# Row-wise prologue, one softmax for two tiles, and weight turns spread over the next logits, in a two-direction graph-attention kernel

**Profile.** The page is one execution under the profiler, slowest core; times in us unless marked ns, Lnnn a source line. Parts: engine busy times, 40 slices in busy tenths (PEclk is TensorE's granted clock), DMA queues, the critical chain, the costliest instruction groups (busy, mean ns, idle before and its releaser), DMA issues.

```text
span 353.5 us, 6813 instructions
## 1 busy us (share of the span) xinstructions
PE 329.2 (93%) x2684; PEld 303.0 (86%) x2684; DVE 271.3 (77%) x476; ACT 130.3 (37%) x251; POOL 88.4 (25%) x76
## 2 busy tenths in 40 slices
PE   6999899899999999999999999999999999999934
PEld 6999789659898989899999999999999898989832
DVE  2754383666899699969996999699969996988481
ACT  3120061416262626252626261625253525252311
POOL 4950000431025203420442043205220622020000
PEclk9995599999999999999999999999999999999985
DMA  6994420003341334313431345034503450301011
GB/s 214 403 387 179 180 103 0 3 16 122 106 178 59 121 116 167 121 59 121 164 139 43 121 162 173 6 121 163 178 2 121 162 180 3 119 2 61 0 59 61
DMA packets 15985, 41.48 MB, mean 117 GB/s; under 512 B 2481, under 2 KB 2641, under 8 KB 15954
## 3 DMA queue, kind: packets, MB, share of 16 engines
q1 hardware_dynamic: 15954, 41.05, 32.4%
HBM read 32.48 MB, written 8.39 MB: 116 GB/s over the span
## 4 chain that ended last, share of the span: by engine, by line
DVE 48%; PE 39%; issue 8%; ACT 2%; DMA 1%; SPq 1%; DVEq 0%; ACTq 0%
PE sP L256 17%; PE lgP L256 16%; DVE den L610 6%; DVE area_c L625 5%; DVE area_a L589 5%; DVE cap L565 5%; DVE mx L596 5%; DVE vb L544 4%; DVE sl L580 4%; DVE area_a L614 3%; DVE area_a L598 3%; PE trP L311 3%; DVE rden L612 3%; PE trP L256 3%; DVE vb L540 2%
## 5 line engine op out<-in xcount | busy, mean ns | idle before, releaser
L256 PE MATMUL sP<-xh,w_hi 128*128 128x256 f32 x256 | 74.8, 292 | 0.4 <-DVE w_lo L632 0.4
L256 PE MATMUL sP<-xl,w_hi 128*128 128x256 f32 x256 | 73.4, 287 | 0.0
L256 PE MATMUL sP<-xh,w_lo 128*128 128x256 f32 x256 | 73.3, 286 | 0.0
L256 PE MATMUL lgP<-t_hi,sh 128*128 128x320 f32 x256 | 63.9, 331 | 6.7 <-DVE area_a L589 4.9
L758 POOL TENSOR_TENSOR xl<-area_b,xh 128x1024 fp32r<-128x1024 f32 x10 | 24.1, 2411 | 151.0 <-ACT xh L442 151.0
L256 PE MATMUL lgP<-t_hi,sl 128*128 128x320 f32 x256 | 58.3, 309 | 0.0
L256 PE MATMUL lgP<-t_lo,sh 128*128 128x320 f32 x256 | 58.1, 308 | 0.0
L256 PEld LDWEIGHTS lgP<-t_hi,sh 128*128 128x128 f32 x256 | 40.6, 188 | 20.0 <-issue 10.1
L457 ACT ACTIVATE sh<-sP 128x512 fp32r<-128x512 f32 x32 | 19.1, 597 | 103.3 <-PE sP L256 103.3
L256 PEld LDWEIGHTS sP<-xh,w_hi 128*128 128x128 f32 x256 | 50.0, 195 | 0.6 <-DVE w_lo L632 0.6
L256 PEld LDWEIGHTS sP<-xl,w_hi 128*128 128x128 f32 x256 | 50.0, 195 | 0.0
(11 more groups left out here) (98 smaller groups left out, 481.3 us busy)
## 6 DMA issues: line engine op xcount, KB each, us to landing
out<-area_c SPq DMA_DIRECT2D x32, 256.0 KB, 2.4
adj_sb<-in_adj SPq DMA_DIRECT2D x8, 880.0 KB, 4.5
area_b<-in_xT SPq DMA_DIRECT2D x10, 512.0 KB, 4.1
xn<-in_xn SPq DMA_DIRECT2D x8, 512.0 KB, 5.7
area_b<-in_xn SPq DMA_DIRECT2D x8, 512.0 KB, 4.6
xT<-in_xT SPq DMA_DIRECT2D x6, 512.0 KB, 4.0
area_b<-in_wkT SPq DMA_DIRECT2D x2, 1024.0 KB, 10.8
area_c<-in_wq SPq DMA_DIRECT2D x8, 256.0 KB, 10.8
```

Of the source, the lines that this page charges most:

```text
L256: return nc.tensor.matmul(o, a, b, start=start, stop=stop, skip_group_check=True)
```

**Starting point.**

| what | value |
|---|---|
| median of 3 runs | 354.59 us |
| time of the profiled execution | 355.63 us |
| span of the profile | 353.5 us |
| TensorE busy | 329.2 us (93%) |
| VectorE busy | 271.3 us (77%) |
| ScalarE busy | 130.3 us (37%) |
| GpSimd busy | 88.4 us (25%) |
| 0 to 60 us: TensorE, VectorE busy | 53.2 us, 29.8 us |
| 74 to 340 us: TensorE, VectorE busy | 259.6 us, 227.7 us |
| 340 to 353.5 us: TensorE, VectorE busy | 4.1 us, 4.8 us |
| granted clock, 20 to 40 us | 0.63 of full |

**Task.**

```python
q_exp = where(x.sum(-1) == 0, 0, q[:, None, :])
self_feat = concat([x, q_exp], -1) @ W_self.T + b_self
output = self_feat
for d in range(2):
    A = (adj_f if d == 0 else swapaxes(adj_f, 1, 2))[:, :, :20, :]      # 11 labels
    cond, vb = A.sum(-1), A @ w_bias + b_bias
    kv = self_feat[:, :20]
    qh = (self_feat @ Wq[d].T + bq[d]).reshape(B, N, H, dh)
    kh = (kv @ Wk[d].T + bk[d]).reshape(B, 20, H, dh)
    aff = einsum('bnhd,bmhd->bnhm', qh, kh) / sqrt(dh)
    aff = where(cond > 0, aff, NEG) + vb                                # for all heads
    w = softmax(aff, -1)
    out_t = einsum('bnhm,bmf->bnhf', w, kv)
    output += einsum('bnhf,hgf->bnhg', out_t, Wout[d]) + bout[d]
return x + relu(output)
```

**Change tried.**

- The self features of the 40 key rows and the keys are computed with the rows as the stationary operand (84 or 80 wide, `hi` and `lo` parts side by side) and the split weights as the moving one, 512 columns at a time. The results are copied out by ScalarE (`rows_a`) and turned back by a small matmul with a matrix that also adds the two halves (`turn_and_add`). The second self weight and the key weights are therefore split too (`w2_hi`, `w2_lo`, `wk_hi`, `wk_lo`), by ScalarE and VectorE.
- `self_rows(1)` runs in the prologue; `value_rows` runs behind the folds; loads are reordered.
- The softmax works on both tiles of a supergroup at once: two `mask` calls, then one of each other operation on 128x1280.
- The weights of a supergroup are turned in the next supergroup, half a tile at a time between parts of the logits. `self_rows` for the next supergroup stands behind the second tile's edges, with the `xl` products last.
- GpSimd's `split_lo` waits for `pv_done`, and its `conditions` is cut in two.

```diff
             for k in range(KC):
-                pe.wait_ge(w1_in[k], 16)
-                self20(k, w1_raw, 2 * KC)
+                pe.wait_ge(w1_hi_ready, k + 1)
+                pe.wait_ge(w1_lo_ready, k + 1)
+                both_parts(trP[0:2 * NV, 1, :], vcq2[:, k, :, :], w1_hi[:, k, :], w1_lo[:, k, :], k == 0, False)
...
-            for d in range(ND):
-                pe.wait_ge(wk_in[d], 16)
-                for c in range(KC):
-                    n = d * KC + c
-                    for f in range(KC):
-                        last = mm(sP[1][:, 0, n * N20:(n + 1) * N20], wk_raw[:, d, f, c * P:(c + 1) * P], s20T[:, f, :],
-                                  n == 0 and f == 0, f == KC - 1)
+            self_rows(1, 0)
...
+            pe.wait_ge(keys2_ready, 2)
+            for d in range(ND):
+                for k in range(KC):
+                    pe.wait_ge(wk_hi_ready, d * KC + k + 1)
+                    pe.wait_ge(wk_lo_ready, d * KC + k + 1)
+                    last = both_parts(lgP[0:2 * N20, d, :], keys2[:, k, :, :], wk_hi[d][:, k, :], wk_lo[d][:, k, :],
+                                      k == 0, k == KC - 1)
+                last.then_inc(krow_done, 1)
+            self_rows(1, 1)
...
                 last.then_inc(fold_done, 1)
+            value_rows()
...
             for g in range(NSG):
                 logits(2 * g, 0, KC)
                 if g == 0:
                     consts(1)
                 edges(2 * g)
                 if g >= 1:
-                    turned(2 * g - 1)
-                logits(2 * g + 1, 0, 2)
+                    turned(2 * g - 2, 0)
+                    turned(2 * g - 2, 1)
+                logits(2 * g + 1, 0, 1)
+                if g >= 1:
+                    turned(2 * g - 1, 0)
+                logits(2 * g + 1, 1, 2)
+                if g >= 1:
+                    turned(2 * g - 1, 1)
+                logits(2 * g + 1, 2, 3)
                 if g >= 1:
                     values(g - 1)
-                else:
-                    value_rows()
-                logits(2 * g + 1, 2, KC)
+                logits(2 * g + 1, 3, KC)
                 edges(2 * g + 1)
+                if 1 <= g < NSG - 1:
+                    self_rows(g + 1, 0)
+                    self_rows(g + 1, 1)
                 if g + 1 < NSG:
-                    if g == 0:
-                        pe.wait_ge(v_ready, ND)
-                    self_rows(g + 1, 0)
-                turned(2 * g)
-                if g + 1 < NSG:
-                    self_rows(g + 1, 1)
                     turn_edges(g + 1)
-            turned(NT - 1)
+            for t in (NT - 2, NT - 1):
+                turned(t, 0)
+                turned(t, 1)
             values(NSG - 1)
...
-            def exponentials(t):
-                act.wait_ge(shifted, t + 1)
-                nc.scalar.activation(logit[t % 2], logit[t % 2], ACT.Exp).then_inc(exp_ready, 1)
+            def exponentials(g):
+                act.wait_ge(shifted, g + 1)
+                nc.scalar.activation(both, both, ACT.Exp).then_inc(exp_ready, 1)
...
             for g in range(NSG):
                 n = g // 2 + 1
                 more = n < NGR
-                shift(2 * g)
+                mask(2 * g)
                 if more:
-                    edge_bias(n, *((0, 3) if g % 2 == 0 else (6, 9)))
+                    edge_bias(n, *((0, 6) if g % 2 == 0 else (6, L)))
+                    if g % 2 == 1:
+                        edge_rows(n)
+                        edge_cap(n)
                 if g >= 1:
                     finish(g - 1)
-                weigh(2 * g)
-                shift(2 * g + 1)
+                mask(2 * g + 1)
+                shift(g)
                 if g + 1 < NSG:
                     self_lo(g + 1, 0)
-                if more and g % 2 == 1:
-                    edge_bias(n, 9, L)
-                    edge_rows(n)
-                if g + 1 < NSG:
                     row_flags(g + 1)
-                weigh(2 * g + 1)
-                if more and g % 2 == 0:
-                    edge_bias(n, 3, 6)
+                total(g)
                 if g + 1 < NSG:
                     self_lo(g + 1, 1)
-                if more and g % 2 == 1:
-                    edge_cap(n)
+                weigh(g)
             finish(NSG - 1)
...
             for g in range(NSG):
-                if g + 1 < NSG:
+                if g % 2 == 1 and (g + 1) // 2 < NGR:
+                    pool.wait_ge(masked, 2 * g + 1)
+                    conditions_end((g + 1) // 2)
+                if 1 <= g < NSG - 1:
+                    pool.wait_ge(pv_done, g)
                     split_lo(g + 1)
                 if g % 2 == 0 and g // 2 + 1 < NGR:
+                    pool.wait_ge(shifted, g + 1)
                     conditions(g // 2 + 1)
```

More of the change, by code:

```diff
@@ L80, in build, with in_t @@
         area_b = sb("area_b", [P, ND * KC * F])
[L81 to L86, removed]
+        wq_raw = area_b[:, :].rearrange("p (d c n) -> p d c n", d=ND, c=KC)
+        xT_0, xT_1, xn_0 = sb("xT_0", [P, KC, SN]), sb("xT_1", [P, KC, SN]), sb("xn_0", [P, 2, F])
+        xT_sb = [xT_0[:, :, :], xT_1[:, :, :], area_b[:, 0:KC * SN].rearrange("p (c n) -> p c n", c=KC)]
+        xn_sb = [xn_0[:, :, :], area_b[:, KC * SN:KC * SN + 2 * F].rearrange("p (k n) -> p k n", k=2)]
         area_c = sb("area_c", [P, ND * KC * F])
-        wq_raw = area_c[:, :].rearrange("p (d c n) -> p d c n", d=ND, c=KC)
+        wk_raw = area_c[:, :].rearrange("p (d c n) -> p d c n", d=ND, c=KC)
         wT = area_c[:, 0:NBLK * SN].rearrange("p (e n) -> p e n", e=NBLK)
         outb = area_c[:, NBLK * SN:NBLK * SN + 4 * F].rearrange("p (s r n) -> p s r n", s=2, r=2)
+        def in_t(t, part):
+            return t[:, :, :, :].rearrange("p b c n -> p (b c n)")[:, part * KC * F:(part + 1) * KC * F]\
+                .rearrange("p (c n) -> p c n", c=KC)
+        w2_hi, w2_lo = in_t(t_hi, 0), in_t(t_lo, 0)
+        wk_hi, wk_lo = (in_t(t_hi, 1), in_t(t_hi, 0)), (in_t(t_lo, 1), in_t(t_lo, 0))
         wo_raw = sb("wo_raw", [P, ND, KC, F])
@@ L121, in build @@
         vcq = sb("vcq", [P, 2 * KC, NV])
+        vcq2 = sb("vcq2", [P, 2 * KC, 2, NV], F32R)
+        keys2 = sb("keys2", [P, KC, 2, N20], F32R)
+        adders = {n: sb(f"adder{n}", [2 * n, n]) for n in (NV, N20)}
         z20 = sb("z20", [P, N20])
@@ L268, in self_rows @@
                         mm(o, w1_hi[:, k, cs], xh[:, k, :], e == 0 and k == 0, False)
-                        mm(o, w1_hi[:, k, cs], xl[:, k, :], False, False)
-                        last = mm(o, w1_lo[:, k, cs], xh[:, k, :], False, k == KC - 1)
+                        mm(o, w1_lo[:, k, cs], xh[:, k, :], False, False)
+                pe.wait_ge(xl_ready, g + 1)
+                for e in range(2):
+                    c = 2 * r + e
+                    cs = slice(c * P, (c + 1) * P)
+                    for k in range(KC):
+                        last = mm(sP[g % 2][:, r, e * SN:(e + 1) * SN], w1_hi[:, k, cs], xl[:, k, :], False, k == KC - 1)
                 last.then_inc(s_done, 1)
@@ L299, in turn_edges, with turned @@
                 pe.wait_ge(flag_ready, g + 1)
-                free(pe, wT_ready, 2 * (2 * g - 2) + 1)
+                free(pe, wT_ready, 4 * (g - 1))
                 for k in range(2):
-                    last = nc.tensor.transpose(trP[0:VK, 0, k * P:(k + 1) * P], vbn[:, (2 * g + k) % TPG, :], ident[:, :])
+                    last = nc.tensor.transpose(trP[0:VK, 1, k * P:(k + 1) * P], vbn[:, (2 * g + k) % TPG, :], ident[:, :])
                 last.then_inc(vbT_done, 1)
[L305 to L312, removed]
+            def turned(t, e):
+                pe.wait_ge(wz_ready, t // 2 + 1)
+                pe.wait_ge(w_ready, t // 2 + 1)
+                free(pe, wT_ready, 2 * (t - 1) + e + 1)
+                for j in range(4):
+                    last = nc.tensor.transpose(trP[0:WR, e, j * P:(j + 1) * P],
+                                               w_flat[t % 2][:, 2 * (4 * e + j) * WB:2 * (4 * e + j) * WB + WR],
+                                               ident[:, :])
                 last.then_inc(tr_done, 1)
@@ L342, in value_rows, with both_parts, turn_and_add @@
             def value_rows():
-                pe.wait_ge(gc_ready, 2 * B)
                 for d in range(ND):
                     pe.wait_ge(wo_in[d], 16)
+                    pe.wait_ge(fold_hi, NFOLD - 3 + d)
+                    pe.wait_ge(fold_lo, NFOLD - 3 + d)
                     for c in range(KC):
-                        last = mm(sP[1][0:N20, d, :], s20T[:, c, :], wo_raw[:, d, c, :], c == 0, c == KC - 1)
+                        last = mm(foldP[d][0:N20, :], s20T[:, c, :], wo_raw[:, d, c, :], c == 0, c == KC - 1)
                     last.then_inc(v_done, 1)
+            def both_parts(o, a, b_hi, b_lo, start, stop):
+                mm(o, a, b_hi, start, False)
+                return mm(o, a, b_lo, False, stop)
+            def turn_and_add(o, rows, n):
```

(123 more changed lines are left out.)

138 lines of the change are left out of this document (61 added, 77 removed).

**Outcome.** New time over old: 1.0171, so slower.

The changed kernel took 361.22 us (median of 4 runs, 360.48 to 361.78) beside 355.10 us for the kernel before (median of 4 runs, 353.71 to 356.45) on the same chip: ratio 1.0171, 95% interval 1.0124 to 1.0218. The profiled execution has a span of 359.8 us, 6.3 us more than before.

The account below looks back on a forecast made before the run. It took TensorE's 16.4 us of work per supergroup, nearly met by the joint softmax chain, as the bound, expecting 16.9 us; 354.6 minus 7 (loop) minus 3 (start) plus 4 (tail) gave 349 us, range 341 to 358.

Parts of the forecast that it names:

- The start nets 3 us: Prologue and first supergroups: key matmuls go, folds start about 1 us earlier, one extra weight turn; 3 us gained.
- a wait of 6 us: Supergroup 1: with its self rows done early, it waits about 6 us for the first weights.
- Folds start about 1 us earlier: Prologue: 13.9 us of key matmuls go, but VectorE, with twelve more weight splits, reaches the keys only near 40 us.
- 14 supergroups give back 7 us: Steady loop: each supergroup falls from 17.4 to 16.9 us as the held-up cap operation moves and weight turns spread.
- TensorE's own work was set at 16.4 us: Steady loop, per supergroup: logits 3.80 each, self halves 2.87 each, sixteen transposes 1.76, values 1.1, edge turn 0.2.
- The joint softmax chain is 9.8 us and nearly meets 9.7: Steady loop: VectorE and ScalarE need 9.8 us for the softmax; TensorE has 9.7 us of work before the first weight turn.
- The price of 1.5 us for a doubled operation: Joint softmax: maximum, subtraction, sum and product about 1.5 us each, as twice the columns of a 0.86 us operation.
- The tail loses 4 us: End of kernel: nothing hides the 9.2 us softmax and four half turns, where one tile's softmax and turn stood.
- The rival: Each supergroup's softmax chain another 0.9 us longer, VectorE late from finish or waiting for GpSimd: 361 us; slower had chance 0.21.

**Why the prediction was wrong.**

The main cause of the slowdown: the softmax of two tiles at once needs work of TensorE beside it, and it has that only in the steady part. The change takes that work away in the first supergroup (256 rows) and has none in the last. TensorE stood still for 6.05 us in supergroup 0 and for 8.9 us before the last weight turns. With the value rows' 7.0 us put back under the first softmax alone the kernel took 351.8 us, with the last softmax taken tile by tile alone 355.1 us, with both and GpSimd's prologue order changed 342.2 us, beside 361.2 us of the changed kernel and 355.1 to 355.9 us of the one before.

The forecast was 349 us, 341 to 358, faster; 361.2 us was measured. Of the 12.2 us between them the start makes about 7.3, the steady part 4.4 and the end 0.6. Step by step:

- **"The start nets 3 us": the step that failed most.** It cost 4.3 us up to supergroup 2. The forecast does not write out how a wait of 6 us ends in a gain; it called the value rows (TensorE's products of the key rows with the output weights, 7.0 us) "only moved", at a cost of nothing, and left the clock out. They were moved away from the place where TensorE came to need them as cover, to one where it was busy anyway. Put back behind the logits of the second tile, under the first softmax, they cut 6.7 us between the first fold (the products of keys and Wq in the prologue) and supergroup 2. The self rows of supergroup 1, 5.7 us that the change had moved into the prologue, brought nothing: with them alone put back the prologue was no shorter, and the kernel took 358.7 us (runs at 356.2, 356.4, 361.0 and 361.3). The wait had the forecast size but not the place: it was expected behind the next logits, for the weights, and came before them, for the row flags (8 columns that tell rows whose sum is zero) and for `self_lo` (the low parts of the self features), which stand behind the joint operations in VectorE's order. With the flags alone moved ahead of the softmax the wait still was 4.44 us, and the kernel took 359.7 us.
- **The clock was left out.** Behind the 6.05 us hole logits took 6.14 us where 3.8 is usual, and behind a wait of 1.63 us before it 5.62: 4.1 us in all, while the forecast reckoned with 3.8 throughout. The granted clock was 0.50 of full from 86.5 to 91.6 us and 0.54 from 74.6 to 78.2, so TensorE ran there for the most part at the lower of its two levels, 1.2 GHz. The kernel before has the same 1.63 us wait, and its logits behind it ran at full speed; why is not shown.
- **"Folds start about 1 us earlier": 2.2 us later.** VectorE did come to the keys near 40 us, as forecast (41.2). But key splits of 0.68 us each took 1.23 and 1.41 on average, and the first operation on the masks 1.64 where 0.35 is usual, because GpSimd worked beside them. Moving GpSimd's fills ahead took 2.9 us out of the stretch from the first key split to the first fold (23.3 to 20.4) and brought the folds to 41.0 us, 2.3 us earlier; the kernel took 358.6 us. The forecast had priced the splits as if VectorE were alone, though it had itself named GpSimd's split beside a slow operation in the kernel before.
- **"14 supergroups give back 7 us": 2.6 us in thirteen.** The direction came true, 17.39 to 17.18 us each, and TensorE then sets the pace. The size was off because TensorE's own work was set at 16.4 us. That sum took the second tile's logits at 3.80 us, but they are cut into pieces by values and, after the change, turns: in the kernel before the pieces took 2.02 and 2.26 us, 0.5 more, so 16.9 us, and only half a microsecond of waiting was there to be won. In the changed kernel the four pieces sum to 4.28 us as well (1.15, 0.87, 0.88 and 1.38), so the further cuts cost nothing more.
- **"The joint softmax chain is 9.8 us and nearly meets 9.7": right.** From the second tile's mask to the end of the weights it took 10.0 and 9.3 us by turns in the steady part, and TensorE came for the weights only when they were ready. Supergroups take 17.36 and 17.05 us by turns, where TensorE's pieces with the edge turn sum to 17.0 in both. VectorE holds it up by 0.3 us in every second one, at the edge turn, whose row flags took 1.52 us beside GpSimd's sum. The price of 1.5 us for a doubled operation was right (1.49). The cap operation (the upper bound of the logits, 160 columns) of 2.42 us fell to 0.33 once GpSimd's split was elsewhere.
- **"The tail loses 4 us": right**, 4.6 us.
- **The rival** named 361 us, and that was the time, by luck: its mechanism, a chain 0.9 us too long in every supergroup, did not happen.

**What to carry to other kernels.**

Longer operations of a batched stage need a longer cover behind them. Before work is moved out of a loop's first turn, ask what it covered there, and price the first and the last turn on their own: here the steady part won 2.6 us and both ends lost 9. Work that is moved ahead is free only if the engine was idle where it goes: self rows of TensorE in a prologue bound by VectorE were, value rows behind the folds were not. And it is free only as long as that bound stands: in the kernel at 342.2 us VectorE waited 0.75 us for TensorE before the folds, and the chain ran through 2.9 us of the same self rows. A sum of an engine's work must be taken from pieces as long as those it is cut into. A start that differs from trace to trace is taken out by measuring from the first event behind it.

**What the runs showed of the hardware.**

Some operations of VectorE do not run beside one of GpSimd's: the two take turns. In the kernel before, the timelines of both engines:

```profile
138.42 2.41 DVE L565 TENSOR_TENSOR cap<-negvb,allow 128x160 f32<-128x160 f32 x1
```

```profile
138.25 2.40 POOL L758 TENSOR_TENSOR xl<-area_b,xh 128x1024 fp32r<-128x1024 f32 x1 [14.94 <-ACT xh L442]
```

The cap operation on 160 columns, 0.32 us where GpSimd was idle, ended at 140.83, just behind GpSimd's split at 140.65. The row flags of the changed kernel, 0.165 us in the median, took 1.47 us when they met GpSimd's sum over 800 columns and ended with it (86.10 and 86.07 us), and moving them only passed the block to the next small operation (1.52 us for 32 columns). In the kernel before it also goes the other way: GpSimd's sum over 320 columns began at 142.66 us, 0.01 us behind VectorE's subtraction, and took 1.54 us; where VectorE was in a reduction, the changed kernel's took 0.86. The Trainium skill, "SBUF — State Buffer", section "SBUF: two separate sides", states that the pair of ports that the two engines share is an exclusive lock held for the whole instruction, taken by whichever starts first, and that on VectorE's side it concerns operations in a 2-port mode, or with two SBUF inputs against a GpSimd operation that reads SBUF. These traces agree: blocked were the cap and the splits (two SBUF inputs). The flags were blocked too, with one source; whether they ran in a 2-port mode no trace shows. The reductions kept their 1.47 to 1.49 us, and the masks that read PSUM their 0.82, beside GpSimd (117.05 us in the changed kernel, with GpSimd's split from 115.79 to 118.19).

The granted clock is not the same from kernel to kernel at the same place. Behind the same wait of 1.63 us the same logits took 5.6 us in four of the traces and 4.1 in three others (granted clock 0.54 in the first part of the one, 1.00 in the other), and the folds took 11.0 us in one kernel and 9.2 in another. The times scatter with it in part. Of ten runs of the kernel with GpSimd's order changed, the four at 354.6 to 356.5 us had a mean granted clock of 0.960 to 0.968, the six at 358.5 to 359.8 us 0.949 to 0.955. But of four runs of the kernel with the self rows put back (356.2, 356.4, 361.0 and 361.3 us) two had the same mean of 0.949 at 356.4 and at 361.0, so something else enters that no trace shows. A difference of 2 us between such kernels is read from a stretch of the trace and not from the median.
